# Audio tower (token mixer, attention, gated experts) on one core: keys expanded by ScalarE, softmax division moved behind the product with V, logits moved to the end of the step

## Chip, core and metric

The kernel runs on one core of a Trainium2 chip. The metric is the device time of one execution in microseconds (us). PE is TensorE, DVE is VectorE, ACT is ScalarE, POOL is GpSimd and SP is SyncE.

## What is computed

The input `x` is 64 clips of 125 frames of 256 numbers. Everything is float32. Cut to what matters here:

```python
# 1. token mixer: pairs of frames, 62 rows a clip
pair = concat(x[:, 0::2], x[:, 1::2])              # [64, 62, 512]
h = layernorm(tanh(pair @ Wd.T + bd) @ Wp.T + bp) * gamma + beta

# 2. attention, 16 heads of 16, on xn = layernorm(h)
latent = (xn @ Wk + xn @ Wv) @ W_down              # [.., 64]
k, v, q = latent @ W_up_k, latent @ W_up_v, xn @ Wq
scores = clip(q @ k.T / 16) * decay                # 62 x 62 per clip and head
h = h + (softmax(scores) @ v) @ Wo

# 3. four experts, mixed by a gate, on xn2 = layernorm(h)
u = sigmoid(xn2 @ Wu + bu)                         # the logits
h = h + sum_i where(ceil(4u) >= i, u / i, 0) * (relu(xn2 @ W1[e_i] + b1) @ W2[e_i] + b2)
```

## The kernel before

The 64 clips are cut into 32 tiles of two clips (124 rows, kept as two times 64 partitions), two tiles are a pair (248 columns). Products of full precision are made of three matmuls on rounded parts (`split_product`): each operand is held as `_hi`, a copy rounded by ScalarE, and `_lo`, the remainder, subtracted by VectorE or GpSimd. So every operand of PE passes through two engines before PE may use it.

The work is a hand-written software pipeline. Each engine has its own `step(s)`, s = 0 to 39, and in it a fixed order; the engines are tied by semaphores alone. In step s these are at work: the hidden groups of the token mixer (`hidden`, four per step while s < 7 = FAST, then two), its second product (`front_end`) with its layer norm on VectorE (`y_center`, `y_scale`) and two tiny GpSimd operations (`y_norm`); keys, queries and values of tile n3 = s - 3 (by pairs, in odd steps); scores and softmax of tile n4 = s - 4; the product with V and the output projection of tile n5 = s - 5; logits and the turned `xn2` of tile n6 = s - 6; and, from step 7 on, units of the experts' layers (`first_layer`, `second_layer`; ScalarE's `ffn_hidden`, VectorE's `ffn_lo`), two per step up to step 28 and four from step 29 = DENSE. Behind step 39 only experts are left, a plain loop of units.

The softmax of one tile goes: PE scores (L1084); VectorE clips from PSUM into `probs` (L865); GpSimd multiplies by the decay (L520), in odd steps behind the remainder of the next input, `x_lo` (L466); VectorE `row_max` (L901) and subtraction (L905); ScalarE exponential (L685); VectorE `row_sum` (L912), reciprocal (L918) and the product `probs` times `row_inv` (L920). In the next step PE turns `probs` (L1121), ScalarE copies them out as `pT` (L669), PE multiplies with V (L1147) into `ps_oT`, ScalarE rounds that into `oT_hi` (L688), VectorE subtracts `oT_lo` (L915), and PE projects with Wo. VectorE then adds this to `resid` (L927), takes its statistics (L929, L931), GpSimd makes the reciprocal root (L536, L538), and VectorE writes `xn2` (L935). In odd steps it goes on with the statistics of the next pair (L944, L947), GpSimd's L543 and L545, and `xn` (L953), which PE turns at the next step's start (L1113).

The keys lie in PSUM after L1132. ScalarE copies them to `k_cp` (L675), and GpSimd spreads them, masked by head, into `k_exp` (L486), once per tile, so that one matmul makes the scores of four heads. Keys and queries share a PSUM bank (`ps_qk`), one after the other. The logits are a product with a sum over 256 columns (L893) near the start of VectorE's step. VectorE's L796 adds an expert's output to `resid`; PE's next `second_layer` into that bank waits for it. `front_end` writes to bank 0 for the first 12 tiles, so that it waits for VectorE's L838 of the tile before.

VectorE's order in a step, cut to the operations the change touches, is in these lines:

```python
ffn_lo(ub)
...
    dve.wait_ge(exp_ok, n4 + 1)
    nc.vector.tensor_reduce(row_sum[:, :], probs[:, n4 % 2, :, 0:S], AX.X, ALU.add).then_inc(sum_ok, 1)
...
    dve.wait_ge(oT_hi_ok, n5 + 1)
    nc.vector.tensor_tensor(oT_lo[:, :, :], ps_oT, oT_hi[:, :, :].bitcast(F32), ALU.subtract).then_inc(oT_lo_ok, 1)
```

Of the kernel before, what the change touches and what calls it, by code (L numbers as in the profile page):

```python
# [100 lines left out]
def y_bank(t):  # L101
    return 0 if t < 2 * (FAST - 1) else 5
# [17 lines left out]
def build(nc, xT, wdT, bdT, wpT, bp, gamma, beta, wq_in, wkT, wvT, wo_in, wdown_in, wupk_in, wupv_in,  # L120
          w12, b1T_in, b2, wu, bu, c_ident, c_decay, c_headmask, c_gate, out):
    ctx = ExitStack()
    with ctx:
# [96 lines left out]
        k_cp = sb("k_cp", [P, 2, KD, ROWS], stack=pa)  # L220
        k_exp = sb("k_exp", [P, 2 * KD, HPQ, S], stack=pa)
# [5 lines left out]
        pT = sb("pT", [P, HEADS // 2, P], stack=pa)  # L227
        oT_hi = sb("oT_hi", [P, KD, P], F32R, pa)
# [1024 lines left out]
```

## Time and profile before

| | |
|---|---|
| runs of the kernel | 1235.59, 1240.84, 1242.6 us; median 1240.84 |
| profiled execution, its own time | 1237.54 us |
| its span, first to last instruction | 1235.7 us |
| mean granted clock of TensorE | 0.945 |
| busy: PE, DVE, ACT, POOL | 1097.7, 736.9, 573.9, 324.1 us |

The span of 1235.7 us is what the trace's rows lie in; 1.8 us of the execution's time lie around it. Rows of a timeline give start, duration, engine, line, operation, output and inputs with shapes; in brackets stands how long the engine had been idle and which operation it was waiting for. Busy time of PE is modelled and counts a matmul at half clock as busy.

### The profile page before, as it was taken

Reading aid. Unit: us, or ns where it says so; the run is one execution under the profiler, and the core shown is the slowest. Engines: PE = TensorE matmul, PEld = TensorE weight load, DVE = VectorE, ACT = ScalarE, POOL = GpSimd, SP = SyncE. Lnnn points to the kernel's source line nnn. Section 1 sums busy time; section 2 is a strip of 40 time slices with the busy share of each in tenths; the row PEclk is TensorE's granted clock in tenths of the full one; section 3 lists DMA queues with packets and bytes.
Section 4 is the critical chain, followed back from the end, with each engine's and each line's share of the span. In section 5 each row is a group of like instructions: output and inputs, shape, how many; then the busy total and the mean of one; then the engine's idle time right before and its main releaser. Section 6 shows DMA issues by size and latency. Waiting matters only on the chain.

```text
span 1235.7 us, 21829 instructions
## 1 busy us (share of the span) xinstructions
PE 1097.7 (89%) x8856; PEld 1015.8 (82%) x8856; DVE 736.9 (60%) x1343; ACT 573.9 (46%) x1159; POOL 324.1 (26%) x353
## 2 busy tenths in 40 slices
PE   4777788798889887876899899999999999999997
PEld 4776687787778777775898899999999999999997
DVE  2456577877777787876788843232456465333433
ACT  3453544445444544435455554444444444444443
POOL 3476453544344434325332100100000000000000
PEclk8988888999899888988899999999999999999999
DMA  5101110111011100030210112122111111021311
GB/s 167 63 17 68 34 34 1 34 34 34 1 34 34 34 1 18 17 136 18 85 34 19 33 34 67 34 66 102 66 34 34 66 34 54 23 90 50 93 58 33
DMA packets 29367, 58.47 MB, mean 47 GB/s; under 512 B 3410, under 2 KB 19540, under 8 KB 28244
## 3 DMA queue, kind: packets, MB, share of 16 engines
q1 hardware_dynamic: 29268, 57.09, 14.3%
q8 instruction: 70, 1.15, 0.4%
q14 instruction: 29, 0.24, 0.1%
HBM read 44.89 MB, written 12.19 MB: 46 GB/s over the span
## 4 chain that ended last, share of the span: by engine, by line
PE 65%; DVE 17%; POOL 6%; issue 5%; ACT 5%; DMA 0%; SPq 0%; DVEq 0%; ACTq 0%; POOLq 0%
PE psum L975 21%; PE psum L976 20%; PE psum L977 20%; DVE probs L905 3%; DVE row_max L901 2%; POOL probs L520 2%; DVE xn L893 2%; POOL x_lo L466 2%; DVE row_sum L912 2%; ACT probs L685 2%; DVE xn L953 1%; DVE probs L865 1%; DVE resid L796 1%; PE psum L1147 1%; DVE fh_lo L785 1%
## 5 line engine op out<-in xcount | busy, mean ns | idle before, releaser
L785 DVE TENSOR_TENSOR fh_lo<-psum,fh_hi 128x496 fp32r<-128x496 f32 x256 | 172.2, 673 | 313.1 <-ACT fh_hi L623 313.1
L975 PE MATMUL psum<-we_hi,fh_hi 128*128 128x256 f32 x1024 | 298.3, 291 | 47.0 <-DVE resid L796 43.2
L977 PE MATMUL psum<-we_hi,fh_lo 128*128 128x256 f32 x1024 | 296.5, 290 | 0.0
L976 PE MATMUL psum<-we_lo,fh_hi 128*128 128x256 f32 x1024 | 296.3, 289 | 0.0
L975 PEld LDWEIGHTS psum<-we_hi,fh_hi 128*128 128x128 f32 x1024 | 200.9, 196 | 57.7 <-issue 50.4
L975 PE MATMUL psum<-x_hi,we_hi 128*128 128x248 f32 (+1 forms) x688 | 234.5, 341 | 0.3 <-DVE fh_lo L785 0.3
L976 PE MATMUL psum<-x_lo,we_hi 128*128 128x248 f32 (+1 forms) x688 | 231.5, 336 | 0.0
L977 PE MATMUL psum<-x_hi,we_lo 128*128 128x248 f32 (+1 forms) x688 | 230.6, 335 | 0.0
L619 ACT ACTIVATE psum<-psum,b1T 128x496 f32<-128x496 f32 x168 | 108.9, 648 | 244.5 <-PE psum L977 244.5
L976 PEld LDWEIGHTS psum<-we_lo,fh_hi 128*128 128x128 f32 x1024 | 201.6, 197 | 6.0
L977 PEld LDWEIGHTS psum<-we_hi,fh_lo 128*128 128x128 f32 x1024 | 202.6, 198 | 0.0
L623 ACT ACTIVATE fh_hi<-psum 128x496 fp32r<-128x496 f32 x256 | 150.4, 588 | 8.2
L617 ACT ACTIVATE psum<-psum,b1T 128x248 f32<-128x248 f32 x176 | 70.5, 440 | 175.9 <-PE psum L977 175.8
L977 PEld LDWEIGHTS psum<-x_hi,we_lo 128*128 128x128 f32 x688 | 133.0, 193 | 13.0
L975 PEld LDWEIGHTS psum<-x_hi,we_hi 128*128 128x128 f32 x688 | 134.2, 195 | 6.9 <-DVE fh_lo L785 0.5
L976 PEld LDWEIGHTS psum<-x_lo,we_hi 128*128 128x128 f32 x688 | 133.9, 195 | 6.2
L498 POOL TENSOR_TENSOR we_lo<-we_raw,we_hi 128x512 fp32r<-128x512 f32 x24 | 31.0, 1301 | 308.1 <-ACT we_hi L631 308.1
L975 PE MATMUL psum<-x_hi,wdT_hi 128*128 128x248 f32 x256 | 75.4, 295 | 17.9 <-POOL x_lo L466 11.7
L520 POOL TENSOR_TENSOR probs<-probs,decay 128x992 f32<-128x992 f32 x32 | 76.3, 2384 | 44.0 <-DVE probs L865 43.9
L976 PE MATMUL psum<-x_lo,wdT_hi 128*128 128x248 f32 x256 | 74.2, 290 | 0.0
L977 PE MATMUL psum<-x_hi,wdT_lo 128*128 128x248 f32 x256 | 73.9, 289 | 0.0
L685 ACT ACTIVATE probs<-probs 128x992 f32<-128x992 f32 x32 | 33.1, 1034 | 79.4 <-DVE probs L905 79.4
(138 smaller groups left out, 1938.0 us busy)
## 6 DMA issues: line engine op xcount, KB each, us to landing
x_hi<-x_spill SPq DMA_DIRECT2D x21, 496.0 KB, 3.5
x_lo<-x_spill SPq DMA_DIRECT2D x21, 496.0 KB, 4.4
x_raw<-in_xT_dram SPq DMA_DIRECT2D x16, 496.0 KB, 3.4
we_raw<-in_w_dram SPq DMA_DIRECT2D x6, 1024.0 KB, 7.5
x_spill<-x_hi SPq DMA_DIRECT2D x16, 248.0 KB, 2.5
x_spill<-x_lo SPq DMA_DIRECT2D x16, 248.0 KB, 2.7
out_dram<-resid SPq DMA_DIRECT2D x16, 192.0 KB
resid<-in_w_dram SPq DMA_DIRECT2D x2, 1024.0 KB, 6.7
```

The source lines that it names most:

```text
L466: nc.gpsimd.tensor_tensor(x_lo[:, :, :].rearrange("p k c -> p (k c)"), x_raw[:, :, :].rearrange("p k c -> p (k c)"), x_hi[:, :, :].rearran ...
L498: nc.gpsimd.tensor_tensor(we_lo[e % 2][:, part(i)], we_raw[:, part(i)], we_hi[e % 2][:, part(i)].bitcast(F32), ALU.subtract).then_inc(we_l ...
L520: nc.gpsimd.tensor_tensor(probs[:, n4 % 2, :, 0:S], probs[:, n4 % 2, :, 0:S], decay[:, :].unsqueeze(1).broadcast_to([P, HEADS, S]), ALU.mu ...
L617: last = nc.scalar.activation(ps_f(i)[:, PC * g:PC * (g + 1)], ps_f(i)[:, PC * g:PC * (g + 1)], ACT.Relu, bias=b1T[:, col:col + 1])
L619: last = nc.scalar.activation(ps_f(i), ps_f(i), ACT.Relu, bias=b1T[:, col:col + 1])
L623: nc.scalar.activation(fh_hi[:, i % SLOTS, :, 0:S], ps_f_clips(i), ACT.Copy).then_inc(f_hi_ok, 1)
L685: nc.scalar.activation(probs[:, n4 % 2, :, 0:S], probs[:, n4 % 2, :, 0:S], ACT.Exp).then_inc(exp_ok, 1)
L785: nc.vector.tensor_tensor(fh_lo[:, i % SLOTS, :, 0:S], ps_f_clips(i), fh_hi[:, i % SLOTS, :, 0:S].bitcast(F32), ALU.subtract).then_inc(f_l ...
L905: nc.vector.tensor_tensor(probs[:, n4 % 2, :, 0:S], probs[:, n4 % 2, :, 0:S], row_max[:, :].unsqueeze(2).broadcast_to([P, HEADS, S]), ALU. ...
L975: nc.tensor.matmul(dst, lhs_hi, rhs_hi, start=first, stop=False)
L976: nc.tensor.matmul(dst, lhs_hi, rhs_lo, start=False, stop=False)
L977: return nc.tensor.matmul(dst, lhs_lo, rhs_hi, start=False, stop=last)
```

## The change

1. *Keys.* `k_cp`, its copy and GpSimd's `expand_k` are gone. ScalarE writes `k_exp` from PSUM in four copies, one per head position, each with a column of `headmask` as its scale, once per pair (`k_exp` holds a pair). For that, queries are now multiplied first into `ps_qk` and copied out, then the keys.
2. *Softmax division.* `probs` stay undivided. ScalarE spreads `row_inv` over 16 columns per head (`inv_x`), PE turns that in the next step with two transposes (`ps_inv`), ScalarE copies it to `inv_T`, and VectorE multiplies `ps_oT` by `inv_T` into a new `oT`. ScalarE rounds `oT` to `oT_hi`, GpSimd subtracts `oT_lo`. VectorE's multiplication stands ahead of `row_sum` and reciprocal.
3. *Logits.* VectorE's product stands right before the next `xn2`, no longer near the step's start.
4. *Banks.* Odd tiles under 8 of `front_end` use bank 7.

```diff
 def y_bank(t):
-    return 0 if t < 2 * (FAST - 1) else 5
+    return 5 if t >= 2 * (FAST - 1) else 7 if t % 2 and t < 8 else 0
...
@@ gpsimd @@
-            def expand_k(n):
-                pool.wait_ge(k_cp_ok, n // 2 + 1)
-                after(pool, sc_sum, n)
-                nc.gpsimd.tensor_tensor(k_exp[:, :, :, :],
...
                 if s:
                     hidden_lo(turned[0])
-                if s % 2 and tile_in(n3):
-                    expand_k(n3)
+                if tile_in(n5):
+                    pool.wait_ge(oT_hi_ok, n5 + 1)
+                    nc.gpsimd.tensor_tensor(oT_lo[:, :, :], oT[:, :, :], oT_hi[:, :, :].bitcast(F32), ALU.subtract).then_inc(oT_lo_ok, 1)
                 hidden_lo(turned[1])
...
@@ scalar @@
                     last.then_inc(pT_ok, 1)
-                p = lat_pair(s)
-                if p is not None:
-                    act.wait_ge(k_sum, p + 1)
-                    after(act, k_exp_ok, 2 * p)
-                    nc.scalar.activation(k_cp[:, :, :, :].rearrange("p j m c -> p m j c"),
-                                         ps_qk.rearrange("p m (j c) -> p m j c", j=2), ACT.Copy).then_inc(k_cp_ok, 1)
+                    act.wait_ge(inv_turned, n5 + 1)
+                    after(act, oT_ok, n5)
+                    nc.scalar.activation(inv_T[:, :, :], ps_inv, ACT.Copy).then_inc(inv_T_ok, 1)
+                if lat_pair(s) is not None:
+                    act.wait_ge(q_sum, lat_pair(s) + 1)
...
                 if tile_in(n5):
-                    act.wait_ge(pv_sum, n5 + 1)
-                    nc.scalar.activation(oT_hi[:, :, :], ps_oT, ACT.Copy).then_inc(oT_hi_ok, 1)
+                    act.wait_ge(oT_ok, n5 + 1)
+                    after(act, at_sum, n5)
+                    nc.scalar.activation(oT_hi[:, :, :], oT[:, :, :], ACT.Copy).then_inc(oT_hi_ok, 1)
...
                     last.then_inc(v_ok, 1)
+                if tile_in(n4):
+                    act.wait_ge(inv_ok, n4 + 1)
+                    after(act, inv_turned, n4)
+                    for m in range(KD):
+                        last = nc.scalar.activation(
+                            inv_x[:, m, :, :, :], row_inv[:, :].rearrange("p (o m h) -> p m o h", m=KD, o=2)[:, m, :, :].unsqueeze(3).broadcast_to([P, 2, HPQ, DH]),
+                            ACT.Copy)
+                    last.then_inc(inv_x_ok, 1)
                 if lat_pair(s) is not None:
-                    act.wait_ge(q_sum, lat_pair(s) + 1)
-                    nc.scalar.activation(q_sb[:, :, :, 0:S], ps_qk.rearrange("p m (b t) -> p m b t", t=S), ACT.Copy).then_inc(q_ok, 1)
+                    act.wait_ge(k_sum, lat_pair(s) + 1)
...
+                    for h in range(HPQ):
+                        last = nc.scalar.activation(k_exp[:, :, :, h, :].rearrange("p m b t -> p (m b) t"),
+                                                    ps_qk.rearrange("p m (b t) -> p (m b) t", t=S), ACT.Copy, scale=headmask[:, h:h + 1])
+                    last.then_inc(k_exp_ok, 1)
...
@@ vector @@
-                if tile_in(n6):
...
-                    dve.wait_ge(xn2_ok, n6 + 1)
-                    dve.wait_ge(xn2_turned, n6 + 1)
-                    nc.vector.tensor_tensor_reduce(xn2[:, :], xn2[:, :], wu_b[:, :], 1.0, 0.0, ALU.mult, ALU.add,
-                                                   logit[:, col:col + 1]).then_inc(logit_ok, 1)
                 y_center(y0)
...
+                if tile_in(n5):
+                    dve.wait_ge(pv_sum, n5 + 1)
+                    dve.wait_ge(inv_T_ok, n5 + 1)
+                    after(dve, oT_lo_ok, n5)
+                    nc.vector.tensor_tensor(oT[:, :, :], ps_oT, inv_T[:, :, :], ALU.mult).then_inc(oT_ok, 1)
                 if tile_in(n4):
-                    dve.wait_ge(exp_ok, n4 + 1)
+                    dve.wait_ge(probs_ok, n4 + 1)
                     nc.vector.tensor_reduce(row_sum[:, :], probs[:, n4 % 2, :, 0:S], AX.X, ALU.add).then_inc(sum_ok, 1)
-                if tile_in(n5):
-                    dve.wait_ge(oT_hi_ok, n5 + 1)
-                    nc.vector.tensor_tensor(oT_lo[:, :, :], ps_oT, oT_hi[:, :, :].bitcast(F32), ALU.subtract).then_inc(oT_lo_ok, 1)
...
-                    dve.wait_ge(inv_ok, n4 + 1)
-                    nc.vector.tensor_tensor(probs[:, n4 % 2, :, 0:S], probs[:, n4 % 2, :, 0:S], row_inv[:, :].unsqueeze(2).broadcast_to([P, HEADS, S]),
-                                            ALU.mult).then_inc(probs_ok, 1)
...
                 y_scale(ym)
+                if tile_in(n6):
...
+                    dve.wait_ge(xn2_ok, n6 + 1)
+                    dve.wait_ge(xn2_turned, n6 + 1)
+                    nc.vector.tensor_tensor_reduce(xn2[:, :], xn2[:, :], wu_b[:, :], 1.0, 0.0, ALU.mult, ALU.add,
+                                                   logit[:, col:col + 1]).then_inc(logit_ok, 1)
                 if tile_in(n5):
                     dve.wait_ge(h1_rstd_ok, n5 + 1)
...
@@ tensor @@
                     last.then_inc(p_turned, 1)
+                    pe.wait_ge(inv_x_ok, n5 + 1)
+                    after(pe, x2_lo_ok, min(n6 + 1, TILES))
+                    after(pe, v_ok, min(n3, TILES))
+                    for m in range(KD):
+                        last = nc.tensor.transpose(ps_inv[:, m, :], inv_x[:, m, :, :, :].rearrange("p o h d -> p (o h d)"), ident[:, :])
+                    last.then_inc(inv_turned, 1)
```

How the change moves instructions, first on VectorE in the odd step 15, from the FFN remainder to the end of the attention part. Before:

```order
L893 ISA xn2,logit<-xn2,wu_b 128x256
L893 ISA logit 128x1
L785 TENSOR_TENSOR fh_lo<-psum,fh_hi 128x8x62
L901 TENSOR_REDUCE row_max<-probs 128x16
L905 TENSOR_TENSOR probs<-probs,row_max 128x16x62
L912 TENSOR_REDUCE row_sum<-probs 128x16
L915 TENSOR_TENSOR oT_lo<-psum,oT_hi 128x256
L918 RECIPROCAL row_inv<-row_sum 128x16
L920 TENSOR_TENSOR probs<-probs,row_inv 128x16x62
L828 BN_STATS y_stats<-psum 128x6
```

and with the change (L940 is the logits' product, L904 the old L905, L913 the new multiplication, L838 the old L828):

```order
L795 TENSOR_TENSOR fh_lo<-psum,fh_hi 128x8x62
L900 TENSOR_REDUCE row_max<-probs 128x16
L904 TENSOR_TENSOR probs<-probs,row_max 128x16x62
L913 TENSOR_TENSOR oT<-psum,inv_T 128x256
L916 TENSOR_REDUCE row_sum<-probs 128x16
L919 RECIPROCAL row_inv<-row_sum 128x16
L838 BN_STATS y_stats<-psum 128x6
```

and at the end of that step:

```order
L929 BN_AGGR h1_mv<-h1_stats 128x2
L856 SCALAR_TENSOR_TENSOR resid<-resid,y_rstd,beta_b 128x256
L940 ISA xn2,logit<-xn2,wu_b 128x256
L940 ISA logit 128x1
L945 TENSOR_SCALAR xn2<-resid,h1_mv,h1_rstd 128x256
```

The logits left the front of the step for its end, the multiplication onto the heads' output stands ahead of `row_sum`, and the 128x16x62 product behind the reciprocal is gone. On ScalarE in the same step, before, from `pT` to the FFN's copy:

```order
L669 ACTIVATE pT<-psum 128x512 x2
L675 ACTIVATE k_cp<-psum 128x2x2x124
L602 ACTIVATE hT<-psum,bd_sb 128x248
L605 ACTIVATE hT_hi<-hT 128x4x62
L685 ACTIVATE probs<-probs 128x16x62
L688 ACTIVATE oT_hi<-psum 128x256
L698 ACTIVATE v_bd<-psum 64x8x16 x4
L704 ACTIVATE q_sb<-psum 128x8x62
L617 ACTIVATE psum<-psum,b1T 128x248 x2
L623 ACTIVATE fh_hi<-psum 128x8x62
```

and with the change (L685 rounds `oT`, L703 spreads the reciprocals, L712 the keys):

```order
L664 ACTIVATE pT<-psum 128x512 x2
L668 ACTIVATE inv_T<-psum 128x256
L672 ACTIVATE q_sb<-psum 128x8x62
L597 ACTIVATE hT<-psum,bd_sb 128x248
L600 ACTIVATE hT_hi<-hT 128x4x62
L681 ACTIVATE probs<-probs 128x16x62
L685 ACTIVATE oT_hi<-oT 128x256
L695 ACTIVATE v_bd<-psum 64x8x16 x4
L703 ACTIVATE inv_x<-row_inv 128x128 x2
L712 ACTIVATE k_exp<-psum,headmask 128x8x62 x4
L612 ACTIVATE psum<-psum,b1T 128x248 x2
L618 ACTIVATE fh_hi<-psum 128x8x62
```

ScalarE copies the queries out ahead of `hT` and the four key copies stand behind `v_bd` and `inv_x`, ahead of the FFN's activation.

## Rows read from the trace of the kernel before

**Rows 1.** The page's parts 1 and 2: busy times; granted clock, 40 slices.

```profile
PE 1097.7 (89%) x8856; PEld 1015.8 (82%) x8856; DVE 736.9 (60%) x1343; ACT 573.9 (46%) x1159; POOL 324.1 (26%) x353
...
PEclk8988888999899888988899999999999999999999
```

**Rows 2.** Waits of PE: waited for, us in total, times, longest.

```profile
PE psum L975 <- DVE resid L796: 43.2, 13, 5.6
PE psum L975 <- DVE oT_lo L915: 35.8, 18, 4.8
PE psum L1113 <- DVE xn L953: 19.4, 14, 3.6
...
PE psum L1008 <- DVE resid L838: 6.6, 6, 1.4
```

**Rows 3.** Timeline of GpSimd, step 15: start, us, instruction [idle before].

```profile
300.06 2.53 POOL L520 TENSOR_TENSOR probs<-probs,decay 128x992 f32<-128x992 f32 x1
303.06 0.67 POOL L480 TENSOR_TENSOR hT_lo<-hT,hT_hi 128x248 fp32r<-128x248 f32 x1 [0.46 <-ACT hT_hi L605]
303.69 1.84 POOL L486 TENSOR_TENSOR k_exp<-k_cp,headmask 128x992 f32<-128x992 f32 x1
...
315.41 0.70 POOL L545 TENSOR_TENSOR h_rstd<-h_ve,neg_half 128x2 f32<-128x2 f32 x1
```

**Rows 4.** Timeline of VectorE, step 15.

```profile
303.85 2.74 DVE L905 TENSOR_TENSOR probs<-probs,row_max 128x992 f32<-128x992 f32 x1
307.69 1.19 DVE L912 TENSOR_REDUCE row_sum<-probs 128x16 f32<-128x992 f32 x1 [1.10 <-ACT probs L685]
...
309.40 1.19 DVE L920 TENSOR_TENSOR probs<-probs,row_inv 128x992 f32<-128x992 f32 x1
310.51 0.42 DVE L828 BATCH_NORM_STATS2 y_stats<-psum 128x6 f32<-128x256 f32 x1
...
313.76 0.41 DVE L935 TENSOR_SCALAR xn<-resid,h_mv,h_rstd 128x256 f32<-128x256 f32 x1 [0.71 <-POOL h_rstd L538]
...
314.75 0.30 DVE L947 BATCH_NORM_AGGREGATE h_mv<-h_stats 128x2 f32<-128x6 f32 x2
...
316.67 1.14 DVE L953 TENSOR_SCALAR xn<-resid,h_mv,h_rstd 128x256 f32<-128x256 f32 x2
```

**Rows 5.** Timeline of PE, steps 15 and 16.

```profile
309.26 0.39 PE L975 MATMUL psum<-wo_hi,oT_hi 128*128 128x256 f32 x1 [1.91 <-DVE oT_lo L915]
...
317.87 0.65 PE L1113 MATMUL psum<-ident_sb,xn 128*128 128x128 f32 x4 [0.53 <-DVE xn L953]
...
325.90 0.55 PE L975 MATMUL psum<-we_hi,fh_hi 128*128 128x256 f32 x1 [3.77 <-DVE resid L796]
```

**Rows 6.** Windows: stretch, length, PE busy (instructions), granted clock, DMA.

```profile
310.70:314.10 3.40, 3.40 (x19) 0.51 0.00 0
325.90:331.30 5.40, 5.40 (x52) 0.52 0.00 0
```

**Rows 7.** Timeline of VectorE, step 16.

```profile
319.77 1.83 DVE L893 CUSTOM_DVE_ANT_0 xn<-xn,wu_b 128x256 f32<-128x256 f32 x1
...
321.53 0.66 DVE L785 TENSOR_TENSOR fh_lo<-psum,fh_hi 128x496 fp32r<-128x496 f32 x1
...
323.32 1.65 DVE L905 TENSOR_TENSOR probs<-probs,row_max 128x992 f32<-128x992 f32 x1
324.89 0.86 DVE L796 SCALAR_TENSOR_TENSOR resid<-psum,w_gate,resid 128x256 f32<-128x256 f32 x2
```

**Rows 8.** Groups by line: xcount, busy us, mean ns, idle before.

```profile
L675 ACT ACTIVATE k_cp<-psum 128x496 f32<-128x496 f32 x16 | 9.6, 599 | 9.2 <-PE psum L1132 9.2
```

**Rows 9.** Timeline of VectorE, steps 5 and 6.

```profile
98.91 2.09 DVE L846 SCALAR_TENSOR_TENSOR resid<-resid,y_rstd,beta_b 128x256 f32<-128x256 f32 x1
...
114.73 0.45 DVE L893 CUSTOM_DVE_ANT_0 xn<-xn,wu_b 128x256 f32<-128x256 f32 x1
```

**Rows 10.** Timeline of PE, step 5.

```profile
104.77 0.58 PE L975 MATMUL psum<-wo_hi,oT_hi 128*128 128x256 f32 x1 [4.78 <-DVE oT_lo L915]
```

More of the change, by code:

```diff
@@ L219, in build @@
         q_sb = sb("q_sb", [P, KD, 4, HALF], stack=pa)
-        k_cp = sb("k_cp", [P, 2, KD, ROWS], stack=pa)
-        k_exp = sb("k_exp", [P, 2 * KD, HPQ, S], stack=pa)
+        k_exp = sb("k_exp", [P, KD, 4, HPQ, S], stack=pa)
         v_bd = sb("v_bd", [P, 2, HEADS // 2, 2, 2, DH], stack=pa)
@@ L227, in build @@
         pT = sb("pT", [P, HEADS // 2, P], stack=pa)
+        inv_x = sb("inv_x", [P, KD, 2, HPQ, DH], stack=pa)
+        inv_T = sb("inv_T", [P, KD, P], stack=pa)
+        oT = sb("oT", [P, KD, P], stack=pa)
         oT_hi = sb("oT_hi", [P, KD, P], F32R, pa)
@@ L998, in front_end @@
                 pe.wait_ge(hT_lo_ok, KF * (p + 1))
-                after(pe, y_cent, t)
+                after(pe, y_cent, t - 1 if t < 8 else t)
                 if y_bank(t) == 5:
@@ L1085, in step @@
                                                         q_sb[rows, m, 2 * (n4 % 2) + clip, :],
-                                                        k_exp[rows, 2 * m + clip, :, :].rearrange("p h k -> p (h k)"), start=True, stop=True)
+                                                        k_exp[rows, m, 2 * (n4 % 2) + clip, :, :].rearrange("p h k -> p (h k)"), start=True, stop=True)
                     last.then_inc(sc_sum, 1)
@@ L1107, in step @@
                     pe.wait_ge(xn_ok, 2 * p + 2)
-                    after(pe, q_ok, p)
+                    after(pe, k_exp_ok, p)
                     if p == 0:
@@ L1143, in step @@
                         for clip in range(2):
+                            cols = slice(HALF * clip, HALF * (clip + 1))
                             for j in range(HEADS // 4):
[L1145 to L1149 removed]
+                                last = nc.tensor.matmul(ps_oT[32 * j:32 * (j + 1), m, cols], v_bd[:, n5 % 2, 4 * m + j, clip, :, :].rearrange("p e d -> p (e d)"),
+                                                        pT[:, 4 * (j // 2) + 2 * m + j % 2, cols], start=True, stop=True)
                     last.then_inc(pv_sum, 1)
@@ L1153, in step @@
                     after(pe, x2_lo_ok, min(n6 + 1, TILES))
+                    after(pe, inv_T_ok, n5 + 1)
                     j = n3 % 2
@@ L1159, in step @@
                     last.then_inc(v_sum, 1)
+                p = lat_pair(s)
+                if p is not None:
+                    pe.wait_ge(q_ok, p + 1)
+                    if p == 0:
+                        pe.wait_ge(wup_lo_ok, 2)
+                    for m in range(KD):
+                        for i, t in enumerate((lat_hi, lat_lo)):
+                            last = nc.tensor.matmul(ps_qk[:, m, :].rearrange("p (b t) -> p b t", t=S), wupk2[:, m * P:(m + 1) * P], t[:, :, 0:S],
+                                                    start=(i == 0), stop=(i == 1))
+                    last.then_inc(k_sum, 1)
                 hidden(turned[1], 0)
```

63 lines of the change are left out of this document (25 added, 38 removed).

## The prediction

> **What bounds the kernel now.** I read the page first. PE is busy for 89% of the span, but the granted clock is at 0.8 to 0.9 of its full 2.4 GHz in the first half and at full speed behind it [rows 1]: the time to be had lies in steps 0 to 39, before about 740 us. PE's list of waits then says on what: `resid` of VectorE's L796 (43.2 us), `oT_lo` of VectorE's L915 (35.8), `xn` of L953 (19.4) and, in the prologue, L838 (6.6) [rows 2]. In the chain of waits and the timeline of two neighbouring steps, 15 (odd, from 295.8 us) and 16 (even, from 315.9), one sees why. Eight such pairs, steps 9 to 24, look alike.
>
> In the odd step PE arrives at the output projection at 307.35 and stands for 1.91 us [rows 5]. `oT_lo` needs only PV, which is long done, but on VectorE it is queued behind `row_sum` (L912), which needs the exponential, which needs L905. L905 took 2.74 us at 303.85, with GpSimd's `k_exp` (1.84 us at 303.69) beside it [rows 3, 4]. The same 128x992 shape takes 1.19 in L920 [rows 4]. So the operation stood still while GpSimd ran. 1.4 us after the wait the clock falls to half, 1.2 GHz, for 3.4 us [rows 6]: worth 0.49 x 3.4 = 1.65 us.
>
> In the even step PE waits 0.53 us for `xn` at 317.87, then 3.77 us until 325.90 for L796 [rows 5], and runs another 5.4 us at half clock [rows 6]. L796 is the end of a VectorE queue: logits (L893), FFN remainder (L785), `row_max`, L905, L796 [rows 7]. L893 took 1.83 us there and 0.45 at 114.73 [rows 7, 9]: it too stood still beside GpSimd's decay product.
>
> **The change, part by part.** Times below are on step 15's and 16's clock.
>
> *Keys by ScalarE.* Per tile GpSimd loses 1.84 us; per pair ScalarE swaps one `k_cp` copy (0.60 us [rows 8]) for four copies of the same width with a scale. 4 x 0.60 = 2.4 us, net +1.8. They stand behind `v_bd` and `inv_x` in the odd step. `v_bd` would end at 307.5, the two `inv_x` need the reciprocal (307.55, below) and some 0.5 us, so the keys end by 310.5; the FFN's first layer reaches ScalarE only at about 311.2. In these steps they are hidden, with 0.7 us to spare. In the prologue they are not (below). The Trainium skill ("ScalarE: Activation LUTs", "What ACT_TABLE_LOAD costs") states that each [128,1] pointer operand adds about 93 ns to an ACTIVATE, and "Rules for kernel authors" there gives multiplications to VectorE; by that four of these overlapped copies would be nearer 2.8 us and the margin 0.3. No row here shows a Copy with such a scale, and it would still be hidden.
>
> *Odd step.* L905 starts at 303.85 as before (`row_max` waits for decay, which ends at 302.6 behind `x_lo` [rows 3]), and nothing of GpSimd runs: 1.19 us, ends 305.05. GpSimd's `hT_lo` now comes behind it instead of before it, because ScalarE has `inv_T` and `q_sb` ahead of `hT`. The multiplication onto `ps_oT` comes next, 0.4 us, for PV is done at 305.0; ScalarE's exponential ends at 306.1 (L905 to L912 was 1.10 [rows 4]), its split of `oT` about 0.35 later (half the width of `k_cp`), GpSimd's `oT_lo` 0.67 later (as `hT_lo`, the same width [rows 3]): with the hops 307.25. PE has two more transposes (four take 0.65 us [rows 5]; 0.25 for two) and arrives at 307.6. The keys' and queries' products only change places. So the wait of 1.91 is gone for 0.25: **1.65 us**, and with no wait before it I expect the slow stretch gone too: **1.65**.
>
> What is late next: VectorE's tail. L828 began at 310.51, right behind L920 (309.40 + 1.19); without L920, and with `row_sum` and reciprocal done by 307.55, it can begin when PE ends the front-end product, 307.65. From L828 to L947's end were 4.54 us (310.51 to 315.05), then 1.06 to `h_rstd`'s end (315.41 + 0.70), then 1.14 for both L953 [rows 3, 4]. The logits now lie before L935, which waited 0.71 us for GpSimd's `h_rstd` [rows 4]; 0.45 us of work fits into that, but GpSimd's tiny steps may then wait for it, so I charge 0.4. `xn` is complete at 307.65 + 4.54 + 0.4 + 1.06 + 1.14 = 314.8, PE's transposes start at 314.9 instead of 317.87: **2.95 us** per odd step, of the 3.3 above. PE, ready at 314.0, waits 0.9 instead of 0.53.
>
> *Even step.* All hangs on that start. L785 cannot profit much from the missing logits, as its operand was ready only 0.15 us before it began; L905 took 1.65 against 1.19, the rest being GpSimd's work begun first [rows 7]. So 0.15 + 0.45 = **0.55 us** (rounded with the row's hops). The wait for L796 stays, near 3 us. After it, PE is the bound up to the next odd step; the path PV, multiply, ScalarE, GpSimd is some 0.8 us longer than ScalarE, VectorE, but front-end and value products cover it.
>
> Pairs: 8 x (2.95 + 0.55) = **28 us**.
>
> *Prologue, steps 0 to 8.* Odd tiles under 8 get bank 7, so the wait for L838 goes in steps 1 to 4: some 5.5 of the 6.6 us [rows 2]. In step 5 `oT_lo` was waited for 4.78 us [rows 10], 1.6 of it because L846 took 2.09 beside `k_exp` [rows 9] (0.47 elsewhere); with the new order 2.0 us go, in step 6 1.6 (as there), in steps 7 and 8 0.4 together. Against that ScalarE's 2.4 us of keys stand before the third `hT` of steps 3, 5 and 7, and `x_hi`, `x_lo` and decay follow it: I take back 3.2 us. Sum 5.5 + 2.0 + 1.6 + 0.4 - 3.2 = **6.3 us**.
>
> *Steps 25 to 39.* Step 25 gains as an odd step without slow stretch, 2.4. Step 27, whose wait for `oT_lo` is the third longest, 1.9 plus perhaps 0.6 of clock; step 29 2; step 28 loses 0.4, for the longer path has no front-end product over it. Steps 30 to 35: L920 (1.19) leaves the queue before L796, but the logits (0.4) enter before the FFN remainder that PE needs next, and the transposes cost 0.25: zero. Together **6.5 us**.
>
> Behind step 39 nothing changes. Total 28 + 6.3 + 6.5 = 41 us. Against the profiled execution's own 1237.5 us: 1196.5. The median of the runs shown is 3.3 us above that execution; I take 2.5 of it: **1199 us**.
>
> **Rivals.**
> - *The slow stretch stays* in the odd steps (the clock may answer to PE's even wait or to the 0.9 us at `xn`). PE is then ready for the transposes at 314.0 + 1.65 = 315.65 instead of waiting until 314.9: 8 x 0.75 = 6 us less, 1205. For it: half clock followed every wait of 1.9 us or more in rows 5 and 6; against: none followed the 0.53 us.
> - *The even slow stretch shortens*, as its wait falls from 3.77 to about 3: if half of the 5.4 us at 0.52 goes, 1.3 x 8 = 10 us more, 1189.
> - *The logits are not free in the tail.* If they hold GpSimd's reciprocal roots up or stand still beside it as in row 7 (1.83), the tail is longer by up to 1.8 us instead of 0.4: 1.4 per odd step and tile of the last stage, 0.5 per even one, 8 x 1.9 + 7 = 22 us less: 1221. For it: L893 and L905 were held to the end of a GpSimd operation [rows 3, 4, 7]; against: GpSimd's operations there are short. The Trainium skill ("SBUF — State Buffer", "SBUF: two separate sides") says the port pair of VectorE and GpSimd is an exclusive lock, which whoever starts first holds for the whole instruction, the other blocks fully. By that rule the held rows agree, and the loss here is bounded by one logits product.
> - *The wait changes its name.* PE waits for GpSimd's `oT_lo` in place of VectorE's, and for the tail: if the split there costs what `k_exp` did (1.84, an upper bound) and a VectorE operation like L905 holds it up besides (1.19), PE gets `oT_lo` at 307.25 + 1.17 + 1.19 = 309.6, as late as now, in every step of that kind. Then neither wait nor slow stretch goes, and what is left is the prologue's bank and the 0.55 us, less the longer path in the last stage: 1236, no change.
> - *ScalarE becomes the bound, slower.* It decides from about 0.8 us per key copy in the pairs, and the kernel is slower from about 1.6. Upper bound per copy: 1.84, GpSimd's whole expansion [rows 3] (lower bound: 0.3, half the width's share). At 1.9 they end at 315.7, the FFN remainder, ahead of L953 in VectorE's queue, at 317.8, `xn` at 319, 1.2 later than now; with three prologue steps at 5.2 more and four late ones at 4, 8 x 1.2 + 16 + 16, less some 20 of gains: +20 us, 1260. Against: a copy of that width is 0.60 in all shapes listed here.
>
> **How the numbers follow.** My case 0.42; slow stretch stays 0.20; even stretch shortens 0.12; logits 0.14: all faster by over 0.5% (6 us, about what a measurement of this kernel can tell from no change), 0.88. The wait renamed 0.07: same. ScalarE 0.05: slower. The range 1185 to 1223 holds the first four, the pairs' lower bound with them; the last two, 0.12, stay outside, and some misjudged prologue or clock.
>
> **What would show it.** L905 at 1.19 in odd steps; PE's wait for `oT_lo` under 8 us in all (from 35.8); the one for L838 near 1; that for L796 still 30 or more; that for `xn` grown to 20 to 30 us; granted clock 1.00 between the odd step's projection and the next transposes; L893 under 0.6; POOL's busy time down by about 40 us, ScalarE's up by 50 or more. I am wrong if PE waits more for `oT_lo` of GpSimd, if ScalarE's key copies exceed 0.8 us, or if the odd steps keep half clock.

## The result, and the profile after

The changed kernel takes **1175.39 us** (median of four runs, 1174.64 to 1178.31), the kernel before, beside it, 1240.87 (1235.59 to 1242.6). The ratio is 0.9483, 95% interval 0.9451 to 0.9516: 64 us faster (0.0517 x 1240). The forecast had the sign, but 1199 was 24 us too high and 1175 lies below its range.

The page of the changed kernel, its parts 1, 2 and 4 (beside [rows 1]):

```profile
PE 1073.6 (92%) x8920; PEld 996.4 (85%) x8920; DVE 640.9 (55%) x1311; ACT 625.9 (53%) x1303; POOL 299.9 (26%) x353
...
PEclk8989999899999999989999999999999999999999
...
PE 75%; DVE 10%; POOL 6%; issue 4%; ACT 4%; DMA 0%; SPq 0%; DVEq 0%; ACTq 0%; POOLq 0%
```

The waits of PE in the changed kernel (beside [rows 2]; L796 is now L806, L953 is L963, L838 is L848, and `oT_lo` comes from GpSimd's L525):

```profile
PE psum L985 <- DVE resid L806: 31.2, 10, 4.3
PE psum L1123 <- DVE xn L963: 20.5, 14, 3.6
PE psum L985 <- POOL oT_lo L525: 12.1, 7, 3.6
...
PE psum L985 <- DVE fh_lo L795: 4.7, 9, 1.2
...
PE psum L1018 <- DVE resid L848: 0.6, 2, 0.3
```

The wait for `oT_lo` fell from 35.8 to 12.1 us, the one for the residual sums from 43.2 to 31.2, the front end's from 6.6 to 0.6. That makes 42 us: well short of 64.

The timeline of the changed kernel in steps 15 and 16 (beside [rows 3 to 5, 7]): the shift by the row maxima, the multiplication, GpSimd's split, PE's projection, the logits, the turn of `xn`, the even step's second layer.

```profile
279.56 1.19 DVE L904 TENSOR_TENSOR probs<-probs,row_max 128x992 f32<-128x992 f32 x1
281.10 0.42 DVE L913 TENSOR_TENSOR oT<-psum,inv_T 128x256 f32<-128x256 f32 x1 [0.35 <-PE psum L1162]
282.20 0.73 POOL L525 TENSOR_TENSOR oT_lo<-oT,oT_hi 128x256 fp32r<-128x256 f32 x1 [0.93 <-ACT oT_hi L685]
...
283.31 0.28 PE L985 MATMUL psum<-wo_hi,oT_hi 128*128 128x256 f32 x1
...
285.99 0.42 DVE L940 CUSTOM_DVE_ANT_0 xn<-xn,wu_b 128x256 f32<-128x256 f32 x1
...
290.37 0.66 PE L1123 MATMUL psum<-ident_sb,xn 128*128 128x128 f32 x4 [0.64 <-DVE xn L963]
...
297.81 0.35 PE L985 MATMUL psum<-we_hi,fh_hi 128*128 128x256 f32 x1 [2.94 <-DVE resid L806]
```

L904 takes 1.19 us, the projection starts without a wait, PE waits 0.64 us for `xn` and 2.94 for the residual sums. The decay product of step 15 starts at 275.96, that of 16 at 291.49 (before: 300.06 and 318.99): 15.53 us in place of 18.93.

Windows of the changed kernel: stretch and length, then the busy time of PE, PE's weight loads, VectorE, ScalarE and GpSimd (instructions in brackets), granted clock, DMA share and GB/s. The first runs from the odd step's projection to the turn, the second lies behind the even step's wait.

```profile
283.30:290.30 7.00, 6.43 (x62) 5.58 (x60) 5.83 (x19) 5.48 (x12) 3.37 (x7) 1.00 0.01 2
299.00:302.40 3.40, 3.40 (x44) 3.01 (x44) 1.47 (x2) 0.99 (x4) 0.52 (x1) 0.52 0.00 0
```

The odd step's slow stretch is gone, that behind the even step's wait is still there in this pair, and is gone in three others.

A ruler for what follows: the start of GpSimd's decay product, once in each step, is called the step's start. "Odd" is the time from an odd step's start to that of the step behind it, "even" the same from an even step's start, over steps 9 to 24; "to 9", "9 to 25" and "25 to end" are stretches of the profiled execution, us. The ratios are those of the medians.

| kernel | ratio | to 9 | odd | even | 9 to 25 | 25 to end |
|---|---|---|---|---|---|---|
| before | 1 | 178.3 | 18.9 | 21.7 to 22.5 | 325.2 | 732.1 |
| changed | 0.948 | 166.3 | 15.5 | 19.8 to 22.2 | 288.4 | 718.4 |
| e1 before, filled | 0.984 | 181.6 | 18.3 | 20.3 | 306.7 | 729.9 |
| e2 changed, filled | 0.942 | 166.6 | 15.5 | 19.8 | 280.5 | 719.1 |
| e3 keys back | 0.958 | 170.2 | 15.6 | 19.8 to 21.1 | 287.9 | 723.3 |
| e4 logits back | 0.951 | 167.6 | 15.5 | 19.9 to 22.3 | 288.8 | 720.1 |
| e5 division alone | 0.964 | 182.3 | 15.6 | 19.9 to 21.4 | 289.2 | 722.3 |
| e6 division back | 0.966 | 169.4 | 16.7 | 20.9 to 21.1 | 299.0 | 726.0 |
| e7 keys alone | 0.982 | 176.7 | 16.8 | 21.5 to 22.7 | 307.2 | 727.3 |
| e8 changed, filled more | 0.942 | 168.8 | 15.5, first 16.6 | 19.8 | 281.6 | 715.8 |
| e9 banks back | 0.957 | 173.1 | 15.5 | 19.8 to 22.2 | 288.3 | 719.8 |
| e10 banks alone | 0.996 | 173.3 | 18.9 | 21.7 to 22.5 | 326.0 | 731.7 |
| e11 multiply late | 0.982 | 180.7 | 17.1 | 21.1 to 22.2 | 307.8 | 734.0 |
| e12 changed, filled from step 10 | 0.942 | 169.6 | 15.5 | 19.8 | 280.6 | 719.4 |
| e13 before, filled from step 9 | 0.981 | 179.2 | 18.3 | 20.3 | 306.8 | 724.8 |
| e14 logits alone | 0.977 | 183.0 | 16.7 | 20.9 to 21.1 | 299.5 | 731.8 |

The even part that ends in step 25 is shorter in all of them (20.6 before, 19.2 changed) and is left out of the column. Programs that are equal up to step 9 differ by up to 3.3 us there (before, e1: 178.3, 181.6), so "to 9" is good to some 3 us.

### The profile page after: what moved, and what is told of

It is laid out like the page before. It is cut to its first block, busy times and chain, and to the rows that moved or that the text cites. A ratio compares the mean times of both kernels' runs of the same rounds, so it can differ in the third digit from the quotient of the medians.

```text
span 1173.1 us, 22258 instructions
## 1 busy us (share of the span) xinstructions
PE 1073.6 (92%) x8920; PEld 996.4 (85%) x8920; DVE 640.9 (55%) x1311; ACT 625.9 (53%) x1303; POOL 299.9 (26%) x353
## 4 chain that ended last, share of the span: by engine, by line
PE 75%; DVE 10%; POOL 6%; issue 4%; ACT 4%; DMA 0%; SPq 0%; DVEq 0%; ACTq 0%; POOLq 0%
PE psum L985 23%; PE psum L987 22%; PE psum L986 22%; PE psum L1162 1%; PE psum L1094 1%; DVE row_max L900 1%; DVE fh_lo L795 1%; DVE xn L963 1%; PE psum L1131 1%; PE psum L1173 1%; POOL h_rstd L533 1%; DVE resid L806 1%; ACT fh_hi L618 1%; PE psum L1123 1%; POOL x_lo L470 1%
## 5 line engine op out<-in xcount | busy, mean ns | idle before, releaser
L985 PE MATMUL psum<-we_hi,fh_hi 128*128 128x256 f32 x1024 | 293.1, 286 | 36.1 <-DVE resid L806 31.2
L986 PE MATMUL psum<-we_lo,fh_hi 128*128 128x256 f32 x1024 | 291.0, 284 | 0.0
L987 PE MATMUL psum<-we_hi,fh_lo 128*128 128x256 f32 x1024 | 291.0, 284 | 0.0
L985 PEld LDWEIGHTS psum<-we_hi,fh_hi 128*128 128x128 f32 x1024 | 196.3, 192 | 46.7 <-issue 33.9
L985 PE MATMUL psum<-x_hi,we_hi 128*128 128x248 f32 (+1 forms) x688 | 231.3, 336 | 0.2 <-DVE fh_lo L795 0.2
L986 PEld LDWEIGHTS psum<-we_lo,fh_hi 128*128 128x128 f32 x1024 | 196.5, 192 | 6.0
L987 PEld LDWEIGHTS psum<-we_hi,fh_lo 128*128 128x128 f32 x1024 | 197.0, 192 | 0.0
L985 PEld LDWEIGHTS psum<-x_hi,we_hi 128*128 128x128 f32 x688 | 130.5, 190 | 6.7 <-DVE fh_lo L795 0.4
L986 PEld LDWEIGHTS psum<-x_lo,we_hi 128*128 128x128 f32 x688 | 130.6, 190 | 6.2
L484 POOL TENSOR_TENSOR hT_lo<-hT,hT_hi 128x248 fp32r<-128x248 f32 x64 | 55.4, 865 | 90.5 <-ACT hT_hi L600 90.3
```

The source lines that it names most:

```text
L484: nc.gpsimd.tensor_tensor(hT_lo[:, p % 2, g, :, 0:S], hT[:, gi % 2, :].rearrange("p (b t) -> p b t", t=S), hT_hi[:, p % 2, g, :, 0:S].bitc ...
L985: nc.tensor.matmul(dst, lhs_hi, rhs_hi, start=first, stop=False)
L986: nc.tensor.matmul(dst, lhs_hi, rhs_lo, start=False, stop=False)
L987: return nc.tensor.matmul(dst, lhs_lo, rhs_hi, start=False, stop=last)
```

## The experiments

The theory I started from: about half of the 64 us is clock, because stretches at half clock shrank. In the window 200 to 480 us the mean granted clock is 0.90 before and 0.96 after.

**The clock: e1, e2, e8, e12, e13.** Matmuls that nobody reads go into PE's waits, so that the wait stays and PE is not idle in it.

```diff
+def fill(n, bank):
+    for _ in range(n):
+        nc.tensor.matmul(psum[:, bank, 0:D], wq_hi[:, 0, 0:P], wq_hi[:, 0, :], start=True, stop=True)
...
+if s % 2 == 0 and 10 <= s <= 28:
+    pe.wait_ge(h1_ok, n5)
+    fill(24, 7)          # e2: fill(16, 7)
 second_layer(None if ua is None else ua - 1)
...
+if s % 2 and 9 <= s <= 25:      # e1 only
+    pe.wait_ge(f_lo_ok, ua + 1)
+    fill(12, 0)
```

> The kernel before, with extra matmuls on the PE that no one reads: 24 (256 columns each, into bank 7) ahead of the second layer that waits for the residual sums in even steps 10 to 28, and 12 (into bank 0) ahead of the query projection in odd steps 9 to 25. They stand inside waits of about 3 and 1.9 us, so they add no work that delays anything by more than some tenths. Theory T (about half of the 65 us that the change saves is clock: half-clock stretches that follow the PE's waits, behind the even step's wait too): with the waits filled the stretches that run at 0.5 disappear from steps 9 to 28, worth about 8 x (0.55 + 2.6) = 25 us: 1215 us or less, down to 1205 if the projection's stretch goes too, although the waits are as long as before. Rival R (slow stretches are beside other waits and cost nothing; the gain is in the operations moved): 1240, no change, or some us more for the 228 extra matmuls.

Measured: 1219.13 us, ratio 0.9839 (0.981 to 0.9868), 20 us less than before. Windows of e1:

```profile
200.00:480.00 280.00, 259.13 (x2652) 242.74 (x2651) 230.11 (x411) 140.24 (x320) 128.77 (x136) 1.00 0.08 25
```

and its waits of PE, the first two lines:

```profile
PE psum L1117 <- DVE xn L953: 29.2, 14, 3.6
PE psum L975 <- DVE oT_lo L915: 23.0, 18, 5.1
```

The clock is full, no instruction of the kernel has changed its place in its queue, and a pair (an odd and an even part) is 2.0 us shorter: 1.45 in the even part, but 0.58 in the odd one, where I had booked 1.65 in the forecast. The wait for `xn` shows why: 29.2 us in place of 19.4. What PE wins at full clock it waits for VectorE's tail. So the rival (slow stretches cost nothing) is out, and so is my price for them.

> The changed kernel, with 16 extra matmuls on the PE (256 columns, bank 7, read by no one) ahead of the second layer that waits for the residual sums in even steps 10 to 28. Theory T: the half-clock stretches left behind that wait (part of the 23.9 us at half clock between 180 and 505 us) go, worth 8 to 12 us: about 1165. Rival R: no change, 1175.

Measured: 1166.38 us, 0.9417 (0.9391 to 0.9443): 8 us below the changed kernel, intervals apart. Timeline of PE in e2, step 16:

```profile
291.81 1.48 PE L991 MATMUL psum<-wq_hi 128*128 128x256 f32 x11
...
294.32 0.36 PE L985 MATMUL psum<-we_hi,fh_hi 128*128 128x256 f32 x1 [1.04 <-DVE resid L806]
```

Every even part but the last is now 19.8 us, where the changed kernel has 19.8 in some and 21.1 or more in others: 1.4 us is the price of that slow stretch. Against e1, with both filled, the change is worth 0.9839 - 0.9417 = 0.042, 52 us, give or take 5: 12 of the 64 are clock.

> The changed kernel with extra matmuls on the PE that no one reads in all its longer waits: 16 (24 from step 26) ahead of the second layer that waits for the residual sums in even steps 10 to 28, 4 to 24 ahead of the turn of the normed rows in even steps 4 to 28, and 8 to 24 ahead of the heads' projection in steps 6, 7, 9, 27 and 29. Theory T: of the half-clock stretches left in the version with the first kind alone (some 31 us between 45 and 525 us) about half goes: 4 to 8 us below it, 1158 to 1162. Rival (those left cost nothing since VectorE or GpSimd is late there anyway): 1166, as the version with the first kind alone.

Edit: besides, 4 to 24 matmuls ahead of the turn in even steps from 4 and 8 to 24 ahead of the projection in steps 6, 7, 9, 27 and 29. Measured: 1167.64, 0.9423 (0.9395 to 0.945), no better than e2. It won 4 us between the starts of steps 25 and 29 and lost 3 by step 25, 1.7 of them between the starts of steps 7 and 8 (20.3 us in place of 18.6) and 1.1 in step 9.

> The changed kernel with the extra matmuls in the waits for the residual sums (16, 24 from step 26), 4 to 24 ahead of the turn of the normed rows from step 10, and 8 ahead of the heads' projection in steps 27 and 29; none ahead of step 10, where they held up the first layers' inputs in the version with all of them (step 8 took 20.3 us in place of 18.6). Theory T: no half-clock stretch from step 10 to the end, the 4.3 us gained between steps 25 and 29 stay and the 3.3 us lost before are not lost: about 1162. Rival: 1166 to 1168, as both versions before.

Measured: 1165.50, 0.942 (0.9386 to 0.9455). Three fillings, one time: e2's ten places carry what can be measured, and the 4 us expected on top did not show. (The profiled execution of e12 is its longest, 1171.8; the others took 1164 to 1165.5.)

> The kernel before with extra matmuls in all its longer waits of the PE from step 9 on: those of the first such run (24 ahead of the second layer in even steps 10 to 28, 12 ahead of the query projection in odd steps 9 to 25), and besides 4 to 24 ahead of the turn of the normed rows in even steps from 10, and 16 ahead of the heads' projection in steps 27 and 29. The counterpart, for the kernel before, of the changed kernel filled from step 10 on (ratio 0.942). Theory T2 (clock is a smaller part than I had thought: it is 12 of the change's 64 us between the two filled pairs so far): no half-clock stretch from step 9 to the end, 1215 or a little less (ratio 0.978 to 0.984), so the change is worth 45 to 52 us at full clock. Rival (half or more of the change is clock): 1200 or less, ratio under 0.970.

Edit: e1's, with e12's further places. Measured: 1214.46, 0.9808 (0.9751 to 0.9865). Windows of e13:

```profile
200.00:480.00 280.00, 262.24 (x2678) 246.10 (x2677) 229.93 (x413) 139.67 (x319) 126.78 (x137) 1.00 0.08 25
```

Against e12 the change is worth 0.039, 48 us, give or take 8. **From step 9 on, clock is 12 to 16 us of the 64.** In steps 4 to 8 neither pair was at full clock: there the stretches at half clock, counted in windows of 0.5 us, shrink from some 24 us before to some 10 after, worth at most 7 us more. Together that stays under half, so that theory fell.

**The parts: e5, e6, e7, e14, e3, e4.** Each is the diff of the change with one part kept or one part undone.

> The kernel before with the division alone moved (reciprocal sums turned, multiplied onto the heads' output, lower half by GpSimd); keys by GpSimd, logits at the front, banks as before. Theory T: the wait for the lower half of the heads' output is shortened only as far as GpSimd lets it, since its expansion of the keys (about 2 us each tile) now stands ahead of the subtraction that was moved to it; still most of the steady steps' gain: 30 to 45 us below the kernel before, 1195 to 1207. Rival (only division and keys together help: the GpSimd's expansion holds VectorE back at the shared port): less than 10 us gained, above 1227.

Measured: 1194.72, 0.9643 (0.9616 to 0.967), 44 us. Its steps 9 to 25 take 289.2 us, the changed kernel's 288.4: there the division alone is the whole gain.

> The changed kernel with the division put back (probabilities scaled on VectorE after the sums, lower half of the heads' output by VectorE from PSUM); keys by ScalarE, logits at the end and banks stay changed. Theory T: the heads' output is again the late one in odd steps, with its wait and what follows at half clock; the prologue keeps part of its 12 us: 1205 to 1225. Rival (the keys are the gain): 1185 or less.

Measured: 1195.72, 0.9656 (0.9632 to 0.9681), 43 us, between the two theories. Of the 36.8 us that the change brings to steps 9 to 25, 26.2 are there without the division.

> The kernel before with the keys alone changed (four copies by ScalarE for a pair, order of key and query projections as in the changed kernel). Theory T: GpSimd was not the late one in steps 9 to 25, so the gain lies in the prologue, where its expansions stand ahead of the centring and splitting work: 3 to 12 us below before, 1226 to 1235. Rival (port held by GpSimd is what slows VectorE in every step): 30 us or more.

Measured: 1215.99, 0.9815 (0.9788 to 0.9843), 23 us, between both. I had put the gain into the prologue, and 18 of its 23 us lie in steps 9 to 25.

> The kernel before with the logits' product alone moved to the end of VectorE's step. Theory: at the front it took 1.77 us on the mean beside GpSimd's decay product (0.42 at the end, in the changed kernel), but with the division still on VectorE that time is on the path in even steps only (fh_lo, row maxima, residual sums behind it): 0.2 to 1.2 us per pair, 2 to 10 us in all, 1228 to 1236. Rival (VectorE's tail is as late as its head, so what leaves the one enters the other): 1238 within 1 us, or some us slower.

Measured: 1211.78, 0.977 (0.9727 to 0.9813; the runs lie between 1206.5 and 1216.0), **28 us** for an operation of VectorE that only changes its place. Expected were 2 to 10. Timeline of e14, VectorE, GpSimd and PE in step 15, where the shift is L894 and the logits are gone from the head:

```profile
296.32 2.35 POOL L520 TENSOR_TENSOR probs<-probs,decay 128x992 f32<-128x992 f32 x1
...
298.70 1.19 DVE L890 TENSOR_REDUCE row_max<-probs 128x16 f32<-128x992 f32 x1 [1.00 <-POOL probs L520]
...
299.93 1.19 DVE L894 TENSOR_TENSOR probs<-probs,row_max 128x992 f32<-128x992 f32 x1
299.95 2.88 POOL L486 TENSOR_TENSOR k_exp<-k_cp,headmask 128x992 f32<-128x992 f32 x1
...
303.80 0.39 PE L976 MATMUL psum<-wo_hi,oT_hi 128*128 128x256 f32 x1 [0.18 <-DVE oT_lo L904]
```

Set this beside [rows 3, 4]. Before, `k_exp` starts at 303.69 and the shift 0.16 us later: `k_exp` takes 1.84, the shift 2.74. Here the shift starts 0.02 us ahead of `k_exp`: the shift takes 1.19, and `k_exp` takes 2.88. All eight odd steps from 9 to 23 of either kernel read the same (the shift 0.16 or 0.17 us behind in one, 0.01 to 0.03 ahead in the other). What moved is the decay product: 2.53 us beside the logits in [rows 3], 2.35 without them. With that PE's wait of 1.91 for `oT_lo` is 0.18. The Trainium skill ("SBUF — State Buffer", "SBUF: two separate sides") says that GpSimd and a VectorE operation with two inputs in SBUF, as the shift has, take their shared port pair as an exclusive lock: whoever starts first holds it for the whole instruction. These rows agree with it: the second one pays, in both orders.

So three edits make the same 1.55 us of each odd step: keys off GpSimd (nothing to collide with), logits out of the head (VectorE is first), division moved (VectorE is first too, by 0.09 us in e5's step 15). In all three the slow stretch behind the odd step's projection is gone as well, which e1 priced at 0.58: together 2.1 us. The odd parts show that this is paid once: 18.9 us before, 16.8 with the keys alone, 16.7 with the logits alone, and 16.7 with both (e6). Alone, division, keys and logits shorten it by 3.3, 2.1 and 2.2 us, together by 3.4: counted apart they come to 8 x 4.2 = 34 us too much. That is nearly all of the gap between the parts alone, 44 + 23 + 28 + 5 (banks, below) = 100 us, and the whole, 64.

> The changed kernel with the keys expanded by GpSimd again from a copy by ScalarE, once per tile, as before; division and logits stay changed. Theory T: GpSimd's expansion comes ahead of its oT_lo in each step, and the lower half of the heads' output is late by up to its duration where GpSimd is behind; with the sum's order of the steps unchanged otherwise, 3 to 15 us slower than the change (1178 to 1190), of which half is clock. Rival (the whole gain is that GpSimd's expansion no longer holds VectorE off the port they share): most of the 65 us goes back, 1220 or more.

Measured: 1185.56, 0.9577 (0.9546 to 0.9608), 12 us behind the change, as expected; but not where I had thought. Steps 9 to 25 cost nothing (287.9 against 288.4), as the shift starts first there. The loss is 3.9 us before step 9 and 4.9 behind step 25, where GpSimd comes first again; timeline of e3, step 25:

```profile
462.45 1.84 POOL L491 TENSOR_TENSOR k_exp<-k_cp,headmask 128x992 f32<-128x992 f32 x1 [2.02 <-ACT k_cp L686]
...
462.49 2.86 DVE L914 TENSOR_TENSOR probs<-probs,row_max 128x992 f32<-128x992 f32 x1
```

> The changed kernel with VectorE's logits back at the head of the step. Theory T: VectorE reaches the cap on the scores and the row maxima 0.4 us later where it is the late one, and the tail is 0.4 us shorter: between -2 and +8 us (1173 to 1183). Rival (the front of the step, not its tail, is where the odd step's time came from): +10 us or more, 1185.

Measured: 1177.63, 0.9507 (0.9482 to 0.9531), 3 us behind the change with the intervals overlapping. Alone the logits' move gives 28 us, on top of the rest hardly anything.

**The place of the multiplication: e11.**

```diff
-if tile_in(n5):
-    ...
-    nc.vector.tensor_tensor(oT[:, :, :], ps_oT, inv_T[:, :, :], ALU.mult).then_inc(oT_ok, 1)
 if tile_in(n4):
     ...
     nc.vector.reciprocal(row_inv[:, :], row_sum[:, :]).then_inc(inv_ok, 1)
+if tile_in(n5):
+    ...
+    nc.vector.tensor_tensor(oT[:, :, :], ps_oT, inv_T[:, :, :], ALU.mult).then_inc(oT_ok, 1)
```

> The changed kernel with VectorE's multiplication onto the heads' output behind the row sums and the reciprocal instead of ahead of them (about 1 us of VectorE's work passed). Theory T: the heads' projection has slack in odd steps since the turn of the normed rows is bound by VectorE's tail, so only a part of it shows, and a wait for the lower half comes back where GpSimd or VectorE is the late one: 4 to 15 us slower than the change, 1179 to 1190. Rival (the order ahead of the sums is not what counts, the turn of the reciprocal sums is enough): 1176, no change.

Measured: 1219.11, 0.982 (0.9772 to 0.9868; the runs lie between 1210.2 and 1224.7): **42 us** of the 64 are gone, give or take 7, nearly three times the most I expected. Timeline of e11, step 15:

```profile
302.51 1.19 DVE L911 TENSOR_REDUCE row_sum<-probs 128x16 f32<-128x992 f32 x1 [1.10 <-ACT probs L681]
303.73 0.25 DVE L914 RECIPROCAL row_inv<-row_sum 128x16 f32<-128x16 f32 x1
303.90 0.36 DVE L919 TENSOR_TENSOR oT<-psum,inv_T 128x256 f32<-128x256 f32 x1
...
304.79 0.72 POOL L525 TENSOR_TENSOR oT_lo<-oT,oT_hi 128x256 fp32r<-128x256 f32 x1 [2.86 <-ACT oT_hi L685]
...
305.57 0.39 PE L985 MATMUL psum<-wo_hi,oT_hi 128*128 128x256 f32 x1 [1.45 <-POOL oT_lo L525]
```

PV ended 2.2 us before (at 301.68), but the multiplication now stands in VectorE's queue behind the row sums, which wait for the exponential. PE's wait for `oT_lo` is 1.45 us in this step and 43.5 in all (12.1 in the changed kernel); the odd part is 1.6 us longer, the even one 0.8 on the mean, the steps ahead of 9 cost 14 more and those behind 25 another 16. I had counted about 1 us of work that is passed (it is 1.19 + 0.25) and not the 1.10 us wait that stands in front of it.

**The banks: e9, e10.** One bank for the first front-end products, with a wait for the centring ahead (`y_bank`, and `after(pe, y_cent, t)`), or the two of the change.

> The changed kernel with the banks of the first eight front-end products put back to one bank, each waiting for the centring of the one before it. So far keys, logits and banks together (division put back) bring step 9 forward by 8.9 us, the keys alone by 1.6 and the logits on the changed kernel by 1.4 at most. Theory T: the second bank brings the rest, 4 to 6 us, all of it ahead of step 9: 1179 to 1182 and the same step lengths from step 9 on. Rival (the prologue's 12 us come from the order of the keys and queries once division and keys are both off GpSimd's and VectorE's way): 1176, no more than 1 us lost.

> The kernel before with the banks of the first eight front-end products alone changed. Theory T: the waits of the front end for the centring (6.6 us in all, 6 of them, the longest 1.4) go, and are worth at most as much: 3 to 7 us, 1231 to 1235, all of it ahead of step 9. Rival: VectorE is the late one there and takes it back, 1238 within 1 us.

Measured: e9 1185.75, 0.9572 (0.9545 to 0.9599), 11 us behind the change; e10 1233.07, 0.9962 (0.9948 to 0.9975), 5 us. PE's wait for the front end's `resid` in e9:

```profile
PE psum L1018 <- DVE resid L848: 5.8, 5, 1.4
```

and in e10:

```profile
PE psum L1008 <- DVE resid L838: 1.3, 2, 0.7
```

In both pairs 5 us of wait go. Step 9 starts 5.1 us earlier in e10 than before, and 6.8 earlier in the changed kernel than in e9; steps 9 to 25 behind it differ by less than 1 us in either pair. The bank is worth about the wait it takes away; between the profiled 6.8 to 8 us and the 11 of the medians lies what such runs leave open.

## Why the forecast was 24 us too high

**Right.** The path: L904 at 1.19 us; the projection without a wait; the turn bound by VectorE's tail; 0.64 us of wait there (forecast 0.9) and 2.94 at the residual sums (forecast near 3); full clock between projection and turn; logits at 0.42; front end's wait 0.6; ScalarE's busy time up by 52 us. The keys on ScalarE stayed hidden but once: PE waits 1.8 us for the first ones, at 64 us. The changed kernel's group of them, beside the copy of [rows 8] without a scale:

```profile
L712 ACT ACTIVATE k_exp<-psum,headmask 128x496 f32<-128x496 f32 x64 | 37.9, 677 | 0.4
```

That is 677 - 599 = 78 ns more for the scale from SBUF. The Trainium skill ("ScalarE: Activation LUTs", "What ACT_TABLE_LOAD costs") has about 93 ns for such an operand: near it.

**Wrong, by term** (steps by the ruler, the profiled executions). The moves of the operations were right; what failed is the size of three terms: the even step's slow stretch, called fixed (5.5 us), the prologue, where the keys' leaving GpSimd brought far more than was booked (5.7), and steps 25 to 39 (7.2).

- *Odd steps, 8 x 2.95.* Measured 8 x 3.37: 3.4 us more. But its two halves of 1.65 were not two gains. At full clock on both sides (e13 against e12: 18.3 to 15.5) the change is worth 2.8, and the slow stretch alone 0.58 (e1), since VectorE's tail is the bound behind it.
- *Even steps, 8 x 0.55, "slow stretch stays".* Measured 9.9 us in place of 4.4. The eight pairs do not look alike, as I had taken them to. Windows of the kernel before, PE alone (busy, granted clock, DMA share, GB/s), in step 16 and in step 10:

```profile
324.00:331.00 7.00, 5.10 (x50) 0.52 0.00 1
205.00:208.40 3.40, 3.40 (x44) 0.52 0.02 5
```

The half clock lasts 7 us in steps 16, 20 and 24 and 3.4 in the five others, and I had read step 16. In the changed kernel it is 3.4 us in steps 16, 20 and 24 (the part is 1.3 to 1.4 us shorter), gone in 14, 18 and 22 (1.9 shorter), the same in step 10 (0.57 shorter, the 0.55 of the forecast) and 7 us in step 12 (0.5 longer). So 0.55 was right where the clock stayed as it was, and the rest is clock. This was the rival of chance 0.12, and it is the step that failed in the steady state: I had called the stretch fixed because the wait ahead of it was nearly as long as before. Why it left three steps and grew in one stays open.
- *Prologue, 6.3.* Measured 12.0, give or take 3. The bank's 5.5 is 5 to 7. The 3.2 us **taken back for ScalarE's keys** were one side of that term: with the keys back on GpSimd step 9 comes 3.9 us later (e3), little more than such a stretch varies. Its two halves say more. Step 4 starts at 72.0 us in the changed kernel and at 69.0 in e3, so the copies on ScalarE do delay it (PE's 1.8 us for the first keys lie there); but from there to step 9 it is 94.2 us against 101.2. Seven kernels with the new bank and ScalarE's keys start step 4 at 71.6 to 72.2, the two with the new bank and GpSimd's keys (e3, e10) at 69.0 and 69.2. The kernel before and e7 read the same way (73.8 and 76.0, then 104.6 and 100.7), though kernels equal up to step 4 differ by as much there. I had listed what the keys delay on ScalarE, and of what their leaving clears on GpSimd only L846 in step 5.
- *Steps 25 to 39, 6.5.* Measured 13.7. Keys are 4.9 of it (e3); in steps 25 and 27, where GpSimd comes first at the shift, it takes 2.86 us in e3 and 1.19 in the changed kernel. And steps 30 to 39, booked at nothing because the logits would take the place of L920, gave 4.2: the parts from the starts of steps 30 and 32 take 16.6 us in place of 17.3.

Sum: 3.4 + 5.5 + 5.7 + 7.2 = 21.8 us over the forecast. The sum forecast 1196.5 for an execution of the same kind; the 2.5 us added for the median did not come.

Two of the signs I had listed also missed. PE's wait for `oT_lo` is 12.1 us, not under 8: the longest stand in steps 5 and 6 (3.6 and 2.9 us), where the path over three engines is the late one. And GpSimd's busy time fell by 24 us and not 40: `k_exp` took 61 with it and `oT_lo` brought 24 back, as counted, but `hT_lo` grew from 44.3 to 55.4, because it now starts behind the shift and is the second at the port. Its group in the changed kernel:

```profile
L484 POOL TENSOR_TENSOR hT_lo<-hT,hT_hi 128x248 fp32r<-128x248 f32 x64 | 55.4, 865 | 90.5 <-ACT hT_hi L600 90.3
```

What stays open: how much of the prologue's 12 us is the clock (the one filling there, e8, gained nothing), and why e9 lost 11 us by the medians and 8 by the profile.

## What to carry to other kernels

When two engines take turns at a port, read which one starts first before you price an edit: an edit that moves a start by 0.2 us can be worth 1.5 us a step, and several edits can be worth the same 1.5. An operation is not placed by its own length but by the waits that stand ahead of it in its queue; the multiplication ahead of the next sums is worth 42 us, and behind them a third of the change is left. Where a wait cannot be removed, spare matmuls in it can give the clock back: e2 beats both kernels, 1166 us. In e8 those in the first steps gave as much away as the others won.

## What the runs showed of the hardware

- A start order with 0.01 to 0.03 us between decides: the first of two operations of 128 x 992 on VectorE and GpSimd takes its 1.19 or 1.84 us, the second 2.7 to 2.9, in eight odd steps of eight, in the kernel before (GpSimd first by 0.16 to 0.17) and in e14 (VectorE first by 0.01 to 0.03).
- Matmuls without a use raise the granted clock: 0.90 to 1.00 over 280 us in e1, with every semaphore wait left in place, 20 us faster. They also cost: with e8's fillers ahead of step 9 the part from step 7's start took 20.3 us in place of 18.6.
- A slow stretch of 3.4 us at half clock cost 1.4 us where PE was the bound, 0.6 where VectorE's tail followed.
